# Four unread products in the batch norm's gap, and transfers of 125 rows cut into 112 and 13

## The edit

`dense` issues four products before the second product; they write the PSUM bank that row tile 3 later starts afresh, and nothing reads them. Every store of 125 rows, and every list broadcast to 125 partitions, is issued as two transfers, of rows 0 to 111 and of rows 112 to 124, both counted by the same semaphore. The waits on those semaphores count the additional transfers.

```diff
+    SR_CUT = [(0, SR // 16 * 16), (SR // 16 * 16, SR)]
...
+    def stored(l, windows):
+        return len(windows) * 16 * (1 + l * len(SR_CUT))
...
             def store_table(l):
                 for t in range(NT):
-                    at, r = row_tile(l - 1, t)
+                    at = row_tile(l - 1, t)[0]
                     sp.wait_ge(staged, (l - 1) * NT + t + 1)
-                    sp.dma_start(table[at:at + r, :], going_at(t)[0:r, :]).then_inc(stored_by(t), 16)
+                    for r0, r1 in SR_CUT:
+                        sp.dma_start(table[at + r0:at + r1, :], going_at(t)[r0:r1, :]).then_inc(stored_by(t), 16)
...
-                    sp.dma_start(pick_src[b][0:SR, :], row[:, 0, :].to_broadcast([SR, SW * P])).then_inc(pick_loaded[b], 16)
+                    for r0, r1 in SR_CUT:
+                        sp.dma_start(pick_src[b][r0:r1, :], row[:, 0, :].to_broadcast([r1 - r0, SW * P])).then_inc(pick_loaded[b], 16)
...
-                v.wait_ge(pick_loaded[b], loads * 32)
+                v.wait_ge(pick_loaded[b], loads * (len(SR_CUT) + 1) * 16)
...
+            BUSY = 4
+
             def dense(l):
...
                 pe.wait_ge(h_copied, early_before(l) + NE1)
                 pe.wait_ge(w2_loaded, l * 16 + 16)
+                for i in range(BUSY):
+                    mm(row_bank(3)[:, :], ident[:, :], w2[:, 0, :], True, True)
                 for t in range(NT):
```

More of the change, by code:

```diff
@@ L842, in _ @@
                 for g, windows in enumerate(STORED):
-                    sp.wait_ge(windows_stored[g], (l + 1) * len(windows) * 16)
+                    sp.wait_ge(windows_stored[g], stored(l, windows))
                 pick_lists(l, (1, 2))
@@ L904, in messages @@
                 for g, windows in enumerate(STORED):
-                    gp.wait_ge(windows_stored[g], (l + 1) * len(windows) * 16)
+                    gp.wait_ge(windows_stored[g], stored(l, windows))
                     if g == len(STORED) - 1:
@@ L1356, in job @@
                     for g, windows in enumerate(STORED):
-                        v.wait_ge(windows_stored[g], len(windows) * 16)
+                        v.wait_ge(windows_stored[g], stored(0, windows))
                     v.tensor_scalar(bounds, count[:, 0:SW + 1], float(SR), None, ALU.mult)
@@ L1485, in stage_row @@
                     g = [t - SPARE - 2 in group for group in STORED].index(True)
-                    v.wait_ge(windows_stored[g], (l + 1) * len(STORED[g]) * 16)
+                    v.wait_ge(windows_stored[g], stored(l, STORED[g]))
                 v.scalar_tensor_tensor(out=going_at(t)[0:r, :], in0=rowbuf[0:r, t, :], scalar=0.0, in1=be_bc[0:r, :],
@@ L1794, in messages @@
                     g = [SPARE in group for group in STORED].index(True)
-                    a.wait_ge(windows_stored[g], (l + 1) * len(STORED[g]) * 16)
+                    a.wait_ge(windows_stored[g], stored(l, STORED[g]))
                 if l in MIXED:
```

## What the kernel has to compute

```python
def _gine_layer(x, src, dst, edge_attr, eps, We, be, W1, b1, gamma, beta, W2, b2):
    e = edge_attr @ We + be
    m = jax.nn.relu(x[src] + e)
    agg = jax.ops.segment_sum(m, dst, num_segments=x.shape[0])
    h = ((1.0 + eps) * x + agg) @ W1 + b1
    mu = jnp.mean(h, axis=0)
    var = jnp.mean(jnp.square(h - mu), axis=0)
    h = (h - mu) * jax.lax.rsqrt(var + BN_EPS) * gamma + beta
    h = jax.nn.relu(h)
    return jax.nn.relu(h @ W2 + b2)
```

## The kernel as it stood

| what | value |
|---|---|
| time, median of 3 runs | 1674.14 us (1672.67 to 1676.91) |
| the profiled execution: time / span | 1677.64 us / 1675.9 us |
| PE busy | 1443.3 us, 86% |
| VectorE busy | 1201.6 us, 72% |
| GpSimd busy | 1027.1 us, 61% |
| ScalarE busy | 922.0 us, 55% |
| TensorE granted clock, mean | 0.937 |
| stores of 250 KB into `x_table` | 30 (24 from `ring`, 6 from `parts`) |
| list broadcasts of 312.5 KB | 39 (36 to `zT`, 3 to `first_list`) |
| the second product, in the chain that ended last | 37.44, 37.48, 37.13 and 37.37 us |

### Its profile

How to read it: one execution, slowest core, us unless ns; L and a number is a source line. 1 busy time by engine, 2 the same in 40 slices (tenths; PEclk the granted TensorE clock), 3 DMA queues, 4 the chain that set the end, 5 groups by cost and what they waited for, 6 DMA issues and landing times.

```text
span 1675.9 us, 21200 instructions
## 1 busy us (share of the span) xinstructions
PE 1443.3 (86%) x6734; PEld 603.8 (36%) x6734; DVE 1201.6 (72%) x2421; ACT 922.0 (55%) x1151; POOL 1027.1 (61%) x1070
## 2 busy tenths in 40 slices
PE   2787988879798988989889999897989989898597
PEld 2233333335443332323433333234423323244264
DVE  7688788986667777677486877675778777674644
ACT  3545454444445775767447767674467766573221
POOL 2777777777236777776066777772367777760133
PEclk9897999988998999999989999999999999898799
DMA  8666777787357777776377877784578777867443
GB/s 266 198 194 193 209 210 209 209 261 212 108 163 219 230 216 222 224 223 201 83 227 207 236 234 224 228 248 109 169 223 234 231 229 225 257 185 258 167 144 106
DMA packets 119091, 343.20 MB, mean 205 GB/s; under 512 B 20712, under 2 KB 24892, under 8 KB 118718
## 3 DMA queue, kind: packets, MB, share of 16 engines
q0 software_dynamic: 85248, 278.41, 56.9%
q1 hardware_dynamic: 32318, 60.78, 11.4%
q10 hardware_dynamic: 1408, 2.56, 0.5%
HBM read 323.61 MB, written 19.96 MB: 205 GB/s over the span
## 4 chain that ended last, share of the span: by engine, by line
PE 45%; DVE 18%; POOL 11%; issue 9%; DMA 8%; ACT 7%; DVEq 1%; POOLq 0%; SPq 0%; ACTq 0%
PE ps L1931 42%; POOL ring L897 11%; DVE ring L1108 10%; ACT ring L1712 6%; DMA ring<-x_table,idxT 5%; DVEq L1139 1%; DVE aggT L1526 1%; PE ps L2008 1%; DVE aggT L1148 1%; PE ps L2098 1%; DVE ring L1454 1%; DMA zT<-slot_table 1%; DMA ring<-in_x 1%; PE ps L2417 0%; DMA x_table<-ring 0%
## 5 line engine op out<-in xcount | busy, mean ns | idle before, releaser
L897 POOL DMA_INDIRECT ring<-x_table,idxT x1014 | 985.1, 972 | 478.5 <-issue 295.1
L1108 DVE SCALAR_TENSOR_TENSOR ring<-ps,wT,ring 128x512 f32<-128x512 f32 x930 | 626.9, 742 | 127.9 <-DMA ring<-x_table,idxT 122.8
L1712 ACT ACTIVATE ring<-ring 128x1536 f32<-128x1536 f32 x322 | 469.9, 1479 | 262.6 <-DVE ring L1108 261.8
L1931 PE MATMUL ps<-ring,onehot 128*32 128x512 f32 x2028 | 380.6, 642 | 131.9 <-ACT ring L1712 119.2
L1931 PE MATMUL ps<-zT,xT 128*32 128x512 f32 (+2 forms) x752 | 284.6, 604 | 0.0
L1931 PE MATMUL ps<-ring,zT 128*128 128x512 bf16 x1080 | 270.7, 381 | 2.2
L1752 ACT ACTIVATE zT<-ps 128x512 f32<-128x512 f32 x336 | 193.2, 595 | 134.5 <-PE ps L1931 130.3
L1931 PEld LDWEIGHTS ps<-ring,onehot 128*32 128x32 f32 x2028 | 60.1, 110 | 331.6 <-ACT ring L1712 274.9
L1931 PE MATMUL ps<-w,zT 128*125 128x512 f32 (+2 forms) x320 | 149.4, 631 | 15.1 <-ACT zT L1842 15.1
L1931 PEld LDWEIGHTS ps<-ring,zT 128*128 128x128 bf16 x1080 | 92.9, 98 | 185.5 <-ACT zT L1752 77.6
L1931 PE MATMUL ps<-aggT,w 128*128 128x256 f32 (+2 forms) x512 | 148.6, 439 | 6.0 <-DVE aggT L1148 6.0
(11 more groups left out here) (330 smaller groups left out, 1359.4 us busy)
## 6 DMA issues: line engine op xcount, KB each, us to landing
ring<-x_table,idxT POOLq DMA_INDIRECT x1014, 3.7
zT<-slot_table SPq DMA_DIRECT2D x36, 312.5 KB
w<-in_L_gnn_W SPq DMA_DIRECT2D x8, 1024.0 KB, 10.9
ring<-in_L_ffn_W SPq DMA_DIRECT2D x16, 512.0 KB, 9.6
x_table<-ring SPq DMA_DIRECT2D x24, 250.0 KB
x_table<-ring SPq DMA_DIRECT2D x9, 256.0 KB
stage<-in_x ACTq DMA_DIRECT2D x9, 256.0 KB
pair_table<-mix SPq DMA_DIRECT2D x9, 256.0 KB
```

The lines of the kernel that those rows point to most:

```text
L897: gp.indirect_dma_start(out=to, out_offset=None, in_=table[:, :], in_offset=bass.IndirectOffsetOnAxis(ap=idx, axis=0)).then_inc(done, 16)
L1108: ins = v.scalar_tensor_tensor(out=at[:, x, :], in0=terms[:, :], scalar=wT[:, c, u:u + 1], in1=at[:, x, :], op0=ALU.mult, op1=ALU.add)
L1712: a.activation(at, at, ACT.Relu).then_inc(relu_done, 1)
L1931: return nc.tensor.matmul(o, lhsT, rhs, start=start, stop=stop)
```

## Expected

The prediction put the second product on the chain, since the next layer's rows come from it tile by tile. From 1674 us it took 11 us for the clock and 7 us for transfers: 1656 us, range 1640 to 1668 us.

## Timing with the edit

About level: a run takes 0.44% less time than it did.

The changed kernel takes 1666.15 us (median of 7 runs, 1662.84 to 1677.27), the kernel before, run beside it, 1674.19 us. The ratio is 0.9956, with a 95% interval of 0.9935 to 0.9976: 7.4 us faster, between 4.0 and 10.9 us. The predicted 1656 us was a gain of 18 us.

What follows compares the result with a forecast made beforehand.

Steps and rivals of the forecast that it cites:

- The clock term: Start of the second product, four layers: half-clock stretches of 4.8 to 8.4 us return to full clock, 11 us, all on the chain.
- the products would fit into the gap: Gap before the second product: eight matmul records, 3.4 us, fit into 3.7 us and keep the clock up at no cost.
- The way to a slower kernel: Gap: products at half clock take 6.8 us, end 3.1 us late per layer, transfers gain nothing; about 1686 us; slower: 0.03.
- the term for the transfers: Stores and list broadcasts of 125 rows, split in two: together some 7 us over three layers.
- The landing of a store: Store of 250 KB: lands 7.9 us after issue, about 4 us with 112 rows; GpSimd starts a layer some 4 us earlier.
- For the stores: GpSimd's earlier start meets its wait for PE to free a ring slot; only 1 us per layer counted.
- For the list broadcasts: They delay gathers VectorE waits for (35.4 us in 260 us), mostly GpSimd's own pace; 1 to 2 us per layer counted.

## Afterwards

### Why the prediction was right in its direction and wrong in its size

Forecast was a gain of 18 us, 11 us from TensorE's clock and 7 us from the transfers; it came to 7.4 us (4.0 to 10.9 us).

**The main cause.** The gain is TensorE's clock in the second product. PE sat idle for 3.8 us in the gap of the batch norm, between the two matrix products of a layer, in each of four layers, and the second product began at half clock (granted clock 0.50 over 4.8 us after the third gap, 1.00 with the change). With four products in the gap the four second products took 138.43 us in place of 149.42 us, 11.0 us less, and with these products alone, every transfer as before, the kernel was 9.0 us faster (5.9 to 12.4 us), about as much as with the whole change in the same comparison (9.7 us, 6.0 to 13.4 us).

**The clock term, forecast at 11 us, was right.** It came from the granted clock of three stretches, 0.50 to 0.66 over 4.8 to 8.4 us, and the second products became 11.0 us shorter. That lay on the path, as forecast, because the next layer's rows come from this product: in the profile with the products alone GpSimd's gathers, which stop for a ring slot that PE frees, resumed 3.4, 3.2 and 2.4 us earlier in the three layers, counted from the start of the second product, and the stretches from one second product to the next were 3.7 to 4.0 us shorter.

**That the products would fit into the gap was right.** They took 3.60 us, a little more than the 3.4 us forecast, and left 0.25 us of idle time. The way to a slower kernel, products at half clock that end late, did not occur in any of the 12 gaps profiled with four products.

**The step that failed is the term for the transfers, 7 us in three layers.** With the transfers split alone, without the four products, the kernel took 0.9998 of its time (0.9981 to 1.0015), so this term is 0 within about 3 us. Three things were wrong in it:

- The landing of a store was put at 7.9 us. That number belonged to a gather that lands in another buffer, listed in the same view. From the issue of the third store to the first gather it took 4.64 us before and 3.02 us after, so there were 1.6 us to gain and not 4.
- For the stores the prediction named the right obstacle, the ring slot that PE frees, but still counted 1 us per layer. With the transfers alone the first gather of a layer came 1.7 us earlier and the wait for the slot grew from 1.95 to 3.95 us. When the gathers resumed after the longest such wait, 0.8 us was left in one layer and nothing in the next, where the resumption came 80.82 us after the start of the second product before and 80.91 us with the transfers alone. With the full change it came after 78.86 and 78.12 us in these two layers, against 78.51 and 78.46 us with the products alone.
- For the list broadcasts 1 to 2 us per layer were counted. VectorE's wait for lists, 6.7 us over three layers, did vanish, but its wait for gathers grew from 118.4 to 121.0 us. GpSimd issues a gather every 1.25 us, 249 to 250 us from the resumption to the last one in these two layers in every kernel, and a layer cannot end before its last gather. The prediction saw this pace in the row and still gave the broadcasts a gain.

What is left of the forecast is the 11 us of the clock. The measured gains are 9.0 us (5.9 to 12.4 us) with the products alone, and 9.7 us (6.0 to 13.4 us) and 7.4 us (4.0 to 10.9 us) in two measurements of the full change. So 11 us lies inside two of the intervals and just above the third. That all three gains are below it may be chance; it is not shown. Half-clock stretches elsewhere differ from run to run by several us (29.2 and 25.0 us for the same layer's end in two profiles of one kernel). The last part of the first product, just ahead of the gap, was caught by one in 3 of 12 layers with four products and in 4 of 8 without, 1.4 to 1.7 us each. That gives no sign that the products make them more frequent, but does not settle it.

### What to carry to other kernels

Before a matrix stage that follows a short wait, compare the granted clock at its start with that at its end: if it is lower at the start, the wait costs this loss of clock on top of its own length. Products of operands that are already loaded, written to a bank that nobody reads yet, are enough to close the gap, if they end before the real work may start.

A faster transfer is worth something only if the engine that starts earlier is not stopped again by a slot that another engine frees, and does not run at a pace of its own from there on. Follow it to the next wait before putting a number on it, and check which transfer a landing time belongs to.

### What the runs showed of the hardware that was not expected

- The clock's fall is not a matter of the length of the idle time alone. 1.97 us idle lost it in one layer of four, 2.83 us idle also in one of four, and 3.78 us in all eight profiled cases. The lower level is half of the full one: 1.2 GHz of 2.4, and eight records of 128x256 took 3.45 to 3.50 us against 1.99 us where most of them fell into it. Nor does a short wait always keep the clock: after the same 1.34 us of idle time the last cut of the first product took 6.37 us in one layer of the kernel before (granted clock 1.00) and 7.93 us in another (0.80).
- Two profiles of the same program have these stretches in different places. The Trainium skill, TensorE: Matmul & The Clock Gate, "Part 1: The HAM clock gate", says that the activity monitor is free-running and does not reset when a kernel starts, so that the place of a switch to the full clock varies from run to run; these two profiles agree, for falls in the middle of a kernel too.
- A store of 125 rows kept the DMA engines 0.28 busy, and cut into 112 and 13 rows it reached 0.42 and 0.00 in neighbouring stretches of 2 us, yet the first gather that waited for it came only 1.6 us sooner after its issue (3.02 us in place of 4.64 us). The runs do not show what the remaining 3.02 us consist of.
